# Transposed reset sums and the candidate scan's result in PSUM columns beside the gate sums, and the two-step seeding at the end of odd steps

## The edit

`turned_r` and `cand_out` lose their SBUF tensors and become columns 64 to 127 of the bank `ps_r` and 64 to 87 of the bank `ps_hn`; the gate sums stay in columns 0 to 63 of either. `input_r`, which writes `ps_r`, now waits until the sigmoid has read `turned_r` (the counter `cand_parts`, two a step), and it is issued behind the step's expert and input products instead of ahead of them.

```diff
-        turned_r = sb("turned_r", [P, BLOCK])
...
-        cand_out = sb("cand_out", [P, 3 * HB])
...
+        turned_r = ps_r[:, BLOCK:2 * BLOCK]
+        cand_out = ps_hn[:, BLOCK:BLOCK + 3 * HB]
...
-                last = input_round(q, pair, 0, ps_r, r_turned, PAIR)
+                last = input_round(q, pair, 0, ps_r, cand_parts, PAIR, 2)
...
-                last = input_round(q, rnd, 1, ps_z, z_rows_ready, ROUND)
+                last = input_round(q, rnd, 1, ps_z, z_rows_ready, ROUND, 1)
...
-            def input_round(q, rnd, gate, ps, emptied, steps):
+            def input_round(q, rnd, gate, ps, emptied, steps, each):
...
-                    pe.wait_ge(emptied, n)
+                    pe.wait_ge(emptied, each * n)
...
                     if gru:
                         gru_step(c, s)
-                    if gru and (s + 1) % PAIR == 0 and n_after < T:
-                        input_r(n_after // STEPS, n_after % STEPS // PAIR)
                     if moe0:
                         moe0_part(c - 1, s, gru)
...
                             keep_warm()
+                    if gru and (s + 1) % PAIR == 0 and n_after < T:
+                        input_r(n_after // STEPS, n_after % STEPS // PAIR)
                     if next_round:
                         input_z(*after)
```

## What the kernel has to compute

```python
def cell(h, x):                       # 256 steps, 4 batch rows, D = 256
    gi = x @ W_ih + b_ih
    gh = h @ W_hh + b_hh
    i_r, i_z, i_n = split(gi, 3); h_r, h_z, h_n = split(gh, 3)
    r = sigmoid(i_r + h_r); z = sigmoid(i_z + h_z)
    n = tanh(i_n + r * h_n)
    return (1 - z) * n + z * h
x = x + moe0(scan(cell, cond, x))     # 8 experts of 256->2x128->256, top 2, and a shared one
x = x + moe1(causal_conv(x, cond))    # 4 taps; 8 experts of 256->16->256, top 2
```

## Where the time went without the edit

| what | value |
|---|---|
| time, median of 3 runs | 511.21 us (510.52 to 513.57) |
| profiled execution | 511.11 us, span 509.4 us |
| granted TensorE clock | 1.00 |
| busy: PE, DVE, ACT, POOL | 94%, 77%, 44%, 20% of the span |
| chain by engine | PE 56%, DVE 35%, issue 5%, ACT 4% |
| L489 transpose of `ps_r`, x256 | mean 249 ns |
| L491 transpose of `ps_hn`, x256 | mean 299 ns |
| L500 candidate scan, x256 | mean 208 ns |
| L505 transpose of `z_rows`, x256 | mean 294 ns |
| L516 state scan, x256 | mean 208 ns |
| L397 sigmoid of `turned_r`, x256 | mean 217 ns |
| L400 sigmoid of `ps_z`, x256 | mean 224 ns |
| L403 tanh of `cand_out`, x256 | mean 218 ns |

### Profiler output for the unedited kernel

One profiled execution on the slowest core, in us unless ns is written; L12 is line 12 of the kernel. 1 busy time (PEld: TensorE's weight loads), 2 busy tenths in 40 slices (PEclk: granted clock), 3 DMA queues, 4 the chain that ended last, 5 costly groups with the idle time before them and its releaser, 6 DMA issues.

```text
span 509.4 us, 33367 instructions
## 1 busy us (share of the span) xinstructions
PE 480.5 (94%) x14726; PEld 375.8 (74%) x14726; DVE 392.5 (77%) x1695; ACT 222.9 (44%) x986; POOL 100.3 (20%) x521
## 2 busy tenths in 40 slices
PE   8999999999999999999999999999999999999897
PEld 6666667777777777777777777777677777777676
DVE  2666667777888778887889778887788878897675
ACT  2333344444444444444444444454444444444341
POOL 1122222222221122222222122222221212222100
PEclk9999999999999999999999999999999999999999
DMA  5700000000000000000000010000000000000000
GB/s 163 288 5 5 5 24 4 5 5 14 15 4 6 14 25 5 3 6 15 24 5 5 4 35 5 5 5 14 26 4 5 5 14 15 4 5 10 19 1 21
DMA packets 6242, 10.67 MB, mean 21 GB/s; under 512 B 1105, under 2 KB 5457, under 8 KB 5842
## 3 DMA queue, kind: packets, MB, share of 16 engines
q1 hardware_dynamic: 6098, 8.55, 5.1%
HBM read 7.50 MB, written 1.05 MB: 17 GB/s over the span
## 4 chain that ended last, share of the span: by engine, by line
PE 56%; DVE 35%; issue 5%; ACT 4%; POOL 0%; POOLq 0%; DVEq 0%
PE ps_r L710 19%; DVE cand_in L491 8%; DVE turned_r L489 7%; DVE cand_out L500 6%; DVE hid L516 6%; PE ps_z L710 5%; PE ps_gu L781 5%; PE ps_hn L705 5%; PE ps_r L690 4%; DVE upd_mul L505 4%; ACT hid L403 3%; PE ps_gu L777 3%; PE ps_gu L855 3%; PE ps_moe L804 3%; PE ps_gi L735 2%
## 5 line engine op out<-in xcount | busy, mean ns | idle before, releaser
L397 ACT ACTIVATE cand_mul<-turned_r 128x8 f32<-128x8 f32 x256 | 55.5, 217 | 197.7 <-DVE turned_r L489 197.4
L365 POOL TENSOR_TENSOR hist<-hid,ones 128x8 f32<-128x8 f32 x256 | 53.6, 209 | 380.1 <-DVE hid L516 380.1
L489 DVE STREAM_TRANSPOSE turned_r<-ps_r 128x64 f32<-128x64 f32 x256 | 63.9, 249 | 82.9 <-PE ps_r L710 79.8
L710 PE MATMUL ps_r<-w_hh,hid 128*8 128x64 f32 x4096 | 106.4, 221 | 22.0 <-DVE hid L516 18.1
L710 PEld LDWEIGHTS ps_r<-w_hh,hid 128*8 128x8 f32 x4096 | 61.8, 94 | 78.0 <-DVE hid L516 72.1
L710 PE MATMUL ps_z<-w_hh,hid 128*32 128x64 f32 x4096 | 110.1, 224 | 0.0
L705 PE MATMUL ps_hn<-w_hh,hid 128*4 128x64 f32 x4096 | 104.4, 219 | 0.4 <-issue 0.4
L710 PEld LDWEIGHTS ps_z<-w_hh,hid 128*32 128x32 f32 x4096 | 88.2, 143 | 0.0
L491 DVE STREAM_TRANSPOSE cand_in<-ps_hn 128x64 f32<-128x64 f32 x256 | 76.5, 299 | 0.6 <-PE ps_hn L705 0.6
L505 DVE STREAM_TRANSPOSE upd_mul<-z_rows 128x64 f32<-128x64 f32 x256 | 75.3, 294 | 0.2 <-ACT z_rows L400 0.2
L705 PEld LDWEIGHTS ps_hn<-w_hh,hid 128*4 128x4 f32 x4096 | 70.4, 87 | 0.6 <-issue 0.5
(11 more groups left out here) (111 smaller groups left out, 448.0 us busy)
## 6 DMA issues: line engine op xcount, KB each, us to landing
gate_up<-in_gu SPq DMA_DIRECT2D x1, 2048.0 KB, 8.2
x_pre<-in_x_c SPq DMA_DIRECT2D x8, 128.0 KB, 2.1
down<-in_dn SPq DMA_DIRECT2D x1, 1024.0 KB, 9.5
x_res<-in_x_c SPq DMA_DIRECT2D x8, 128.0 KB, 2.0
out_c<-out_sb SPq DMA_DIRECT2D x8, 128.0 KB, 1.7
w_hh<-in_w_hh SPq DMA_DIRECT2D x1, 768.0 KB, 6.0
w_ih<-in_w_ih SPq DMA_DIRECT2D x1, 512.0 KB, 4.3
w_ih<-in_w_ih SPq DMA_DIRECT2D x1, 256.0 KB, 4.7
```

The costliest lines, as they stand in the source:

```text
L489: nc.vector.transpose(turned_r[:, :], ps_r[:, 0:BLOCK]).then_inc(r_turned, 1)
L710: last = nc.tensor.matmul(gate_round(ps, quad, steps), hid_in_round(s, k, steps), gate_cols(w_hh, k, gate, quad), start=False, stop=True, ...
```

## A guess before measuring

Three limits alternate in the recurrence: TensorE's other work (56% of the span), VectorE's chain (35%) and ScalarE. Saving 2 to 3 us in 136 steps, minus what a full TensorE takes back, gave 511.2 - 2 = 509.2 us, range 505.8 to 514.0.

## Timing with the edit

New time over old: 0.9867, so faster.

The kernel after the change took 504.52 us (median of 4, 503.5 to 506.7), before 511.22 us (510.52 to 513.57). The ratio is 0.9867, 95% interval 0.9822 to 0.9912: 6.7 us or 1.3% faster. Its profiled execution took 503.5 us with a span of 501.8 us; the granted TensorE clock stayed at 1.00.

A forecast was written before the change was run, and what follows sets the result against it.

The forecast's parts named there:

- the moved seeding: TensorE in odd steps: eight seeding matmuls (0.20 us) go behind the other matrix work; in-order queue, same sum, so zero.
- the sigmoid and the tanh: Both 8-column ScalarE activations, 217 ns from SBUF, now read PSUM: estimated 170 to 180 ns, 40 ns saved on each.
- the writes into PSUM: Two VectorE instructions now write PSUM: nearly nothing added, as a 64-column memset takes 112 ns into either memory.
- an earlier sigmoid of z: ScalarE, freed sooner, starts L400 earlier, giving z transpose L505 perhaps 20 ns: 136 steps x 0.015 to 0.02 us, 2 to 3 us.
- The shorter tanh: ScalarE's tanh, reading PSUM, 40 ns faster: it lets the last scan follow the earlier z transpose.
- The strongest way to slower: VectorE transpose or scan writes PSUM 60 ns slower: adds 6 us over some 150 steps, 517 us; over 1% slower: 0.14.

## Afterwards

### Why the prediction was wrong

**The main cause was taken as worth nothing.** The prediction gave the moved seeding zero, because TensorE runs in order and its sum of work stays the same. The work did stay the same, but the wait in it did not. Ahead of the expert and input products the seeding waited for the reset transpose, and everything queued behind it waited too. In the median odd step of the kernel before, the seeding started 0.33 us behind the start of the z matmuls, and in 119 of 127 odd steps it started 0.055 us behind the end of the transpose; with a second bank, so that it had nothing to wait for, it started 0.24 us behind the start of the z matmuls. Those 0.09 us of standstill, in 127 odd steps where TensorE is mostly the limit, are the main cause: with the seeding moved alone and both tiles in SBUF the kernel took 504.41 us, like the whole change (504.52 us), against 511 before. With the wait removed but the seeding left in its place, by reset sums in two banks in turn, it took 505.57 us (that kernel leaves out the sum over the experts' units, with the same matmuls). With both tiles in PSUM and the seeding in its old place the wait was 0.27 us longer, and it took 540.45 us. The wait could be read in the timeline of the kernel before: in one odd step the transpose ends at 31.97 us and the seeding starts at 32.02. The prediction's size of the seeding, 0.20 us, was off as well: from its start to the next matmul's start it is 0.23 us in the old place and 0.13 us in the new one.

**Why not all of it was earned.** The order after the change is not free either: z matmuls to the next wide matmul 0.36 us and seeding to the next step's matmuls 0.13 us make 0.49 us, against 0.33 + 0.23 = 0.56 before; that is 0.07 us less in TensorE's queue. The mean interval fell by 0.054 us, as the chain through VectorE takes about 1.80 us a step whatever TensorE does: 51 of the 127 intervals behind odd steps were below 1.815 us before, and 101 are after.

**The tiles in PSUM: the single instructions came out near the forecast, the gain from them did not.** The prediction had the sigmoid and the tanh at 170 to 180 ns, 40 ns less; they came to 184 ns, 33 to 34 less. It had the writes into PSUM at nearly nothing more, by two memsets of equal length; the transpose grew by 15 ns and the scan by 9. It then had an earlier sigmoid of z pull the z transpose and the last scan forward by 15 to 20 ns in 136 steps, 2 to 3 us. That did not happen: the z sigmoid starts 0.47 us behind the start of the reset transpose in both kernels, as the reset sigmoid begins 0.014 us later and the z sigmoid follows it 0.015 us sooner. From the reset transpose to the state scan it is 1.054 us against 1.058, and the candidate scan's result alone in PSUM gave a ratio of 0.9985 (0.9965 to 1.0006). With the seeding at the end of odd steps in both kernels, the tiles in SBUF took 504.41 us and those in PSUM 504.52, and the recurrence of the profiled executions 463.4 and 463.2 us. So where the forecast had 2 to 3 us, the profiled recurrences show 0.2, and the times, with intervals of 2 us to either side, show no gain; the measured 6.7 us have another cause. The shorter tanh did leave the chain (from 3% of the span to nothing), but the z transpose, which ends beside it, took its place: counted from the start of the reset transpose, the tanh ended at 1.019 us before and ends at 0.993 after, the z transpose at 1.021 and 1.019.

The Trainium skill (Perfetto Trace Analysis, Optimizing Scalar/DVE Operations) puts a ScalarE access at about 93 ns on SBUF and 51 on PSUM, and a VectorE access at about 60 and 125 ns; it gives them as busy times of the engine, not as durations in a profile. The direction agrees with the trace on both engines. As an estimate from the page's figures, ScalarE should be 42 ns shorter and VectorE 65 ns longer with PSUM; here the activations were 33 to 34 ns shorter and the VectorE writes 15 and 9 ns longer, so the measurement decides.

**The strongest way to slower** was a VectorE write 60 ns longer, which would have given 517 us. The writes were longer by a quarter of that at most (15 and 9 ns), and the z sigmoid and the instructions behind it started no later for them.

**What the PSUM tiles cost.** They would have made the seeding's old place much worse, as a reset sum turned inside its own bank makes the seeding wait for the sigmoid as well, and the counter that was used also for the transpose of the candidate sums, which ended last (540.45 us). The move and the tiles are thus one change in form only: within the noise the move earns everything, and is worth as much without the tiles. The Trainium skill (PSUM — Partial Sum Buffer, PSUM bank collisions raise a hardware error) says that PSUM is to be guarded by bank and quadrant and not by address; what happens without that wait was not tried, so no run here shows it.

### What to carry to other kernels

On an engine that runs in order, look at each instruction's wait before calling a reordering neutral: compare its start with the end of what it waits for. If it always starts just behind that end, and the engine's earlier work would have let it start sooner, put work that needs nothing ahead of it. Shortening an instruction that ends beside an equally long one on another engine gains nothing, so compare both ends of each join first. A wait that blocks a full engine's queue can cost nearly its full length each time (0.23 of 0.27 us, when this one was made longer). Taking out the 0.09 us of the kernel before gave back 0.05 us a time, as VectorE's chain then set the step. A second buffer and a later place did this about equally well (505.57 and 504.41 us, within the noise).

### What the runs showed of the hardware

- A stop of 0.1 us between groups of small matmuls is not seen as idle time. The seeding's group had 0.2 us of idle time in total before the change, although it started late in 119 of 127 odd steps: the matmuls' records in the trace overlap (16 of them start within 0.20 us, each 0.22 us long, with ends that the profile models), so the last one's record covers the gap. It shows only in the distance of the starts, and in PE's busy time, which fell by 6.9 us with the same instructions. The stop became visible as a wait only when it grew. From the waits of the kernel with both tiles in PSUM and the seeding in its old place:

```profile
PEld ps_r L690 <- DVE cand_in L491: 36.7, 119, 0.3
PE ps_r L690 <- DVE cand_in L491: 21.8, 124, 0.3
```

- Equal memsets (112 ns for 64 columns in either memory) did not foretell the cost of a write: a transpose of 64 columns grew from 249 to 264 ns and a scan of 24 from 208 to 217 ns with the result in PSUM. The next instruction on VectorE did not start later for it (0.225 us behind the start of L489 before, 0.226 after).
- Where the seeding stands changes its price without any wait: the next matmul starts 0.23 us behind it when that is a 128-row one, and 0.13 us when it is the next step's narrow group. Why was not examined.
